# Twelve feature chunks of the second layer in pass one, with four raw buffers

## The edit

EARLY goes from 10 to 12, so chunks 10 and 11 also take part in second-layer products during pass one: 162 double chunks for 145 before, and 238 chunks in pass two for 255. The turns of pass two are then 20, 19, ... 9 and eight times 8 chunks long (before: down to 10). Native chunks are 154 for 164, all in pass one. The raw ring has four buffers in place of five. `w_sb` and `bl_sb` take over the memory of `wu_sb` and `bu_sb` and are loaded after pass one. In pass two the store of the output and the reloads of x1 and of the saved part move from position 8 of a turn to position 7. `feat` becomes a list of tensors at the same place (left out below where only its indexing changes).

```diff
-EARLY = 10
-RAW, SPLIT = 5, 2
+EARLY = 12
+RAW, SPLIT = 4, 2
-STAY_NATIVE = (11, 13, 14, 16, 17, 18)
+STAY_NATIVE = (13, 14, 16, 17, 18)
 def is_native(b, k):
-    return k in STAY_NATIVE or (1 <= k <= 8 and b <= k)
+    return k in STAY_NATIVE or (1 <= k <= 9 and b <= k)
...
-    wi_sb, wu_sb, w_sb = sb("wi_sb", [128, F]), sb("wu_sb", [128, F]), sb("w_sb", [128, F])
-    bi_sb, bu_sb, bl_sb = sb("bi_sb", [128, F]), sb("bu_sb", [128, F]), sb("bl_sb", [128, F])
+    wi_sb, wu_sb = sb("wi_sb", [128, F]), sb("wu_sb", [128, F])
+    bi_sb, bu_sb = sb("bi_sb", [128, F]), sb("bu_sb", [128, F])
+    w_sb, bl_sb = wu_sb, bu_sb
...
             def load_constants():
-                for dst, src in ((wi_sb, wi), (wu_sb, wu), (w_sb, w), (bi_sb, bi), (bu_sb, bu), (bl_sb, bl)):
+                for dst, src in ((wi_sb, wi), (wu_sb, wu), (bi_sb, bi), (bu_sb, bu)):
+                    act.dma_start(dst[:], src).then_inc(consts_loaded, 16)
+
+            def load_second_constants():
+                act.wait_ge(x_used, NB)
+                for dst, src in ((w_sb, w), (bl_sb, bl)):
                     act.dma_start(dst[:], src).then_inc(consts_loaded, 16)
...
-                if st.turn > NB and st.pos == 8:
+                if st.turn == NB and st.pos == 12:
+                    load_second_constants()
+                if st.turn > NB and st.pos == 7:
                     store_out(st.b - 1)
-                if st.p == 2 and st.pos == (st.length - 3 if st.b == 0 else 8):
+                if st.p == 2 and st.pos == (st.length - 3 if st.b == 0 else 7):
                     load_rows(st.b)
```

More of the change, by code:

```diff
@@ L155, in gnn_kernel @@
     feat_at = (nc.sbuf_base + 31) // 32 * 32
-    feat = sb("feat", [128, SLOTS, C, F], f32r)
-    feat_f32 = nc.alloc_sbuf_tensor_at("feat_f32", [128, SLOTS, C, F], f32, offset=feat_at)
+    feat = [sb(f"feat{i}", [128, C, F], f32r) for i in range(SLOTS)]
+    feat_f32 = [nc.alloc_sbuf_tensor_at(f"feat_f32_{i}", [128, C, F], f32, offset=feat_at + i * C * F * 4)
+                for i in range(SLOTS)]
     raw = sb("raw", [128, RAW, C * R])
@@ L215, in h2_target @@
     def h2_target(n):
-        return feat_f32[:, H2_LO[n]] if n < EARLY or n == NB - 1 else res
+        return feat_f32[H2_LO[n]] if n < EARLY or n == NB - 1 else res
     block = nc.Block()
@@ L237, in load_item @@
             def load_item(k):
-                sp.dma_start(feat_f32[:, ITEM_LO[k]], items[k]).then_inc(item_loaded[k], 16)
+                sp.dma_start(feat_f32[ITEM_LO[k]][:], items[k]).then_inc(item_loaded[k], 16)
             def load_h2(k):
@@ L242, in load_h2 @@
                 sp.wait_ge(chunk_used, step_at(1, NB - 1, OLD_ITEM[k]).g + 1)
-                sp.dma_start(feat_f32[:, H2_LO[k]], h2_dram[k]).then_inc(h2_loaded[k - EARLY], 16)
+                sp.dma_start(feat_f32[H2_LO[k]][:], h2_dram[k]).then_inc(h2_loaded[k - EARLY], 16)
             for st in STEPS:
@@ L284, in convert @@
                     act.wait_ge(h2_loaded[c.k - EARLY], 16)
-                nc.scalar.activation(feat[:, c.hi], feat_f32[:, c.lo], ACT.Copy).then_inc(feat_hi_ready, 1)
+                nc.scalar.activation(feat[c.hi][:], feat_f32[c.lo][:], ACT.Copy).then_inc(feat_hi_ready, 1)
             def load_constants():
-                for dst, src in ((wi_sb, wi), (wu_sb, wu), (w_sb, w), (bi_sb, bi), (bu_sb, bu), (bl_sb, bl)):
+                for dst, src in ((wi_sb, wi), (wu_sb, wu), (bi_sb, bi), (bu_sb, bu)):
[3 more added lines that the diff above has]
+                for dst, src in ((w_sb, w), (bl_sb, bl)):
                     act.dma_start(dst[:], src).then_inc(consts_loaded, 16)
@@ L405, in convert @@
                     dve.wait_ge(chunk_used, step_at(1, c.k, c.k).g + 1)
-                nc.vector.tensor_tensor(feat[:, c.lo], feat_f32[:, c.lo], feat[:, c.hi].bitcast(f32),
+                nc.vector.tensor_tensor(feat[c.lo][:], feat_f32[c.lo][:], feat[c.hi][:].bitcast(f32),
                                         ALU.subtract).then_inc(feat_lo_ready, 1)
@@ L516, in tail2 @@
                 if pos == 2:
+                    if n == 0:
+                        dve.wait_ge(consts_loaded, 16 * 6)
                     dve.wait_ge(x1_loaded, 16 * (n + 1))
@@ L548, in _ @@
                 if st.turn == 0 and st.pos == NB - 1:
-                    dve.wait_ge(consts_loaded, 16 * 6)
+                    dve.wait_ge(consts_loaded, 16 * 4)
             for pos in range(7):
@@ L573, in multiply @@
                         for t, rows in enumerate(st.rows):
-                            last = nc.tensor.matmul(out_, feat_f32[0:rows, lo, t], raw[0:rows, st.slot, t * n:t * n + n],
+                            last = nc.tensor.matmul(out_, feat_f32[lo][0:rows, t], raw[0:rows, st.slot, t * n:t * n + n],
                                                     start=opens and t == 0, stop=closes and t == st.tiles - 1)
@@ L581, in multiply @@
                     for t, rows in enumerate(st.rows):
-                        nc.tensor.matmul(out_, feat[0:rows, lo, t], high[0:rows, t * n:t * n + n],
+                        nc.tensor.matmul(out_, feat[lo][0:rows, t], high[0:rows, t * n:t * n + n],
                                          start=opens and t == 0, stop=False)
-                        last = nc.tensor.matmul(out_, feat[0:rows, hi, t], high[0:rows, t * n:t * n + n],
+                        last = nc.tensor.matmul(out_, feat[hi][0:rows, t], high[0:rows, t * n:t * n + n],
                                                 start=False, stop=False)
@@ L589, in multiply @@
                     for t, rows in enumerate(st.rows):
-                        last = nc.tensor.matmul(out_, feat[0:rows, hi, t], low[0:rows, t * n:t * n + n],
+                        last = nc.tensor.matmul(out_, feat[hi][0:rows, t], low[0:rows, t * n:t * n + n],
                                                 start=False, stop=closes and t == st.tiles - 1)
@@ L623, in tail2 @@
                 if pos == 3:
+                    if n == 0:
+                        pe.wait_ge(consts_loaded, 16 * 6)
                     pe.wait_ge(s_ready, NB + n + 1)
@@ L645, in _ @@
                 if st.turn == 0 and st.pos == NB - 1:
-                    pe.wait_ge(consts_loaded, 16 * 6)
+                    pe.wait_ge(consts_loaded, 16 * 4)
             for pos in range(4):
```

## The program it belongs to

```python
h  = relu(layernorm(x))
x1 = x + relu(adj @ (item_feat @ W_item.T + b_item) + h @ W_user.T + b_user)
h2 = relu(layernorm(x1))
d  = where(isinf(rowsum(adj) ** -0.5), 0, rowsum(adj) ** -0.5)
out = x1 + (d[:, None] * adj * d[None, :] @ h2) @ W.T + b
```

## The kernel as it stood

| what | value |
|---|---|
| time, median of 3 | 2368.87 us (2363.96 to 2370.43) |
| profiled execution, its own time | 2365.57 us |
| span of the profiled execution | 2363.7 us |
| PE busy | 2340.8 us (99%) |
| DVE busy | 2110.3 us (89%) |
| ACT busy | 1039.2 us (44%) |
| chain that ended last | PE 93%, DVE 3%, DMA 2%, ACT 1% |
| DMA | 704.57 MB, mean 298 GB/s |

### One profiled run, no edit

How to read it: one execution, slowest core, us unless ns; L and a number is a source line. 1 busy time by engine, 2 the same in 40 slices (tenths; PEclk the granted TensorE clock), 3 DMA queues, 4 the chain that set the end, 5 groups by cost and what they waited for, 6 DMA issues and landing times.

```text
span 2363.7 us, 24607 instructions
## 1 busy us (share of the span) xinstructions
PE 2340.8 (99%) x9544; PEld 1703.7 (72%) x9544; DVE 2110.3 (89%) x1719; ACT 1039.2 (44%) x847; POOL 0.7 (0%) x7
## 2 busy tenths in 40 slices
PE   8999999999999999999999999999999999999999
PEld 4555566666777777777777777778788778888887
DVE  7999999999999989899899899898888888888887
ACT  2133232333343343333333333334766666666665
POOL 0000000000000000000000000000000000000000
PEclk9999999999999999999999999999999999999999
DMA  9878777776666666676676666667999999999997
GB/s 395 328 293 305 301 263 278 284 274 258 257 258 232 262 245 230 238 260 237 240 257 233 249 248 234 252 212 261 366 390 385 384 386 380 401 390 393 387 386 288
DMA packets 117764, 704.57 MB, mean 298 GB/s; under 512 B 13072, under 2 KB 14096, under 8 KB 42512
## 3 DMA queue, kind: packets, MB, share of 16 engines
q1 hardware_dynamic: 98496, 669.48, 74.2%
q10 hardware_dynamic: 19152, 33.53, 3.9%
HBM read 685.21 MB, written 17.74 MB: 297 GB/s over the span
## 4 chain that ended last, share of the span: by engine, by line
PE 93%; DVE 3%; DMA 2%; ACT 1%; issue 1%; SPq 0%; ACTq 0%; DVEq 0%
PE s_ps L574 22%; PE s_ps L590 17%; PE s_ps L582 17%; PE s_ps L584 17%; PE part_ps L584 5%; PE part_ps L582 5%; PE part_ps L590 5%; DMA raw<-adj 2%; DVE a_lo L413 1%; DVE acc L432 1%; DMA feat_f<-items 1%; PE nat L627 1%; ACT a_hi L275 1%; PE nat L609 1%; PE nat L607 1%
## 5 line engine op out<-in xcount | busy, mean ns | idle before, releaser
L275 ACT ACTIVATE a_hi<-raw 128x2048 fp32r<-128x2048 f32 (+2 forms) x491 | 902.7, 1842 | 849.9 <-PE part_ps L584 263.2
L413 DVE TENSOR_TENSOR a_lo<-raw,a_hi 128x2048 fp32r<-128x2048 f32 (+2 forms) x491 | 1077.2, 2198 | 211.5 <-ACT a_hi L275 209.3
L432 DVE TENSOR_TENSOR acc<-acc,raw 128x2048 f32<-128x2048 f32 (+1 forms) x360 | 795.1, 2209 | 11.4 <-DVE acc L432 0.5
L582 PE MATMUL s_ps<-a_hi,feat 128*128 128x512 f32 (+2 forms) x1924 | 791.4, 413 | 2.0 <-ACT a_hi L275 2.0
L584 PE MATMUL s_ps<-a_hi,feat 128*128 128x512 f32 (+2 forms) x1924 | 737.8, 385 | 0.0
L574 PE MATMUL s_ps<-raw,feat_f 128*128 128x512 f32 (+1 forms) x1312 | 576.6, 587 | 6.3 <-DMA raw<-adj 6.3
L590 PE MATMUL s_ps<-a_lo,feat 128*128 128x512 f32 (+2 forms) x1924 | 521.7, 390 | 10.3 <-DVE a_lo L413 9.7
L582 PEld LDWEIGHTS s_ps<-a_hi,feat 128*128 128x128 f32 (+1 forms) x1924 | 361.3, 188 | 112.3 <-issue 44.7
L574 PEld LDWEIGHTS s_ps<-raw,feat_f 128*128 128x128 f32 x1312 | 248.1, 190 | 263.6 <-issue 253.9
L590 PEld LDWEIGHTS s_ps<-a_lo,feat 128*128 128x128 f32 (+1 forms) x1924 | 351.8, 188 | 112.2 <-issue 25.4
L584 PEld LDWEIGHTS s_ps<-a_hi,feat 128*128 128x128 f32 (+1 forms) x1924 | 361.7, 188 | 87.3 <-issue 23.4
(11 more groups left out here) (56 smaller groups left out, 580.4 us busy)
## 6 DMA issues: line engine op xcount, KB each, us to landing
raw<-adj SPq DMA_DIRECT2D x587, 1024.0 KB, 6.8
raw<-adj SPq DMA_DIRECT2D x38, 768.0 KB, 6.0
raw<-adj_last SPq DMA_DIRECT2D x28, 544.0 KB, 4.0
x_and_d<-x1d ACTq DMA_DIRECT2D x20, 258.0 KB, 5.0
x_in<-x_and_d ACTq DMA_DIRECT2D x20, 258.0 KB, 8.0
feat_f<-items SPq DMA_DIRECT2D x20, 256.0 KB, 9.6
x_in<-xs ACTq DMA_DIRECT2D x20, 256.0 KB, 2.9
out<-res ACTq DMA_DIRECT2D x20, 256.0 KB, 6.1
```

Source lines behind the costliest of these rows:

```text
L275: nc.scalar.activation(a_hi[:, st.s % SPLIT, 0:st.width], raw[:, st.slot, 0:st.width], ACT.Copy).then_inc(a_hi_ready, 1)
L413: nc.vector.tensor_tensor(a_lo[:, st.s % SPLIT, 0:st.width], raw[:, st.slot, 0:st.width], a_hi[:, st.s % SPLIT, 0:st.width].bitcast(f32), ...
L432: nc.vector.tensor_tensor(here, here, raw[:, st.slot, 0:st.width], ALU.add).then_inc(summed, 1)
L582: nc.tensor.matmul(out_, feat[0:rows, lo, t], high[0:rows, t * n:t * n + n], start=opens and t == 0, stop=False)
```

## On the chip

New time over old: 1.0185, so slower.

The changed kernel took 2412.06 us (median of 4 runs, 2408.11 to 2414.19) against 2368.84 us in the same comparison: a ratio of 1.0185, 95% interval 1.0171 to 1.0200, so 43 us slower.

What follows compares the result with a forecast made beforehand. The prediction took TensorE to bound both passes. Its terms summed as 2369 - 8 + 11 + 20 + 9 = 2401 us, lowered to 2393 us for sooner reloads, range 2360 to 2425.

Steps and rivals of the forecast that it cites:

- TensorE bounds both passes: Whole kernel: TensorE limits both passes; in 1900:2100 of pass two it was busy 199.86 of 200 us.
- ten native chunks fewer save 8 us: Pass one: ten native chunks become split ones, 3.52 us of TensorE each against 2.72, so about 8 us go.
- the 17 moved products cost the same in either pass: Second-layer products moved from pass two to pass one: same TensorE price, only 17 loads of 1 MB vanish.
- ScalarE's wait for res at position 7: Pass two, 11 longer turns: wait plus 1.97 us of issues delay position 8's a_hi, about 1 us each, 11 us.
- the saved part comes too late: Eight last turns: part wanted two chunks after issue, not three; about 3 us late, 2.5 taken for each, 20 us.
- the four buffers at 9 us in both passes: Both passes: raw-buffer cycle of 10.9 us, not 13.6, with small transfers a larger share of a turn's traffic: 9 us.
- reloads should land sooner with fewer raw loads queued: Reloads in pass two: fewer queued raw loads let them land sooner, so 2393 us was taken in place of 2401.

## Looking back

### Why the time rose, and where the prediction was right and wrong

The kernel is slower because, by the profiles, pass two took 48 us and pass one 6 us more than TensorE's work called for, against 8 us saved. There are two causes, and neither is the moved work: the raw ring of four buffers in place of five, and the store and reloads at position 7 of a turn in place of 8, which hold up ScalarE in the turns of pass two and bring the saved part too late in the turns of 8 chunks. The ring alone, put into the kernel before, cost 39.6 us (2405.91 against 2366.34 us); position 7 alone, put into it, 27.2 us (2393.55). They overlap. In the changed kernel with its 2412.06 us, issuing the reload of the saved part at position 3 gave 22.0 us. Computing res one position earlier on top of it gave 8.3 us by the medians, but nothing in pass two by the profiles. The fifth buffer then gave 28.2 us. The kernel with all three took 2353.60 us, 0.75% less than the kernel before in the same comparison. It leaves out four item loads and multiplies with the features of another chunk to make room for that buffer, so its output is not the wanted one; about 2 us may be owed to these loads. The fifth buffer alone gave only 13.4 us, since TensorE then idled for ScalarE where it had idled for data.

- The prediction said that TensorE bounds both passes, that ten native chunks fewer save 8 us and that the 17 moved products cost the same in either pass. That was right for the work; but in pass two of the changed kernel TensorE was no longer full (196.28 us busy of 200, before 199.86). Fifteen of them cost 2.72 us and two, of the narrow block 19, 1.51 us: 43.8 us. With all three losses gone, pass two took 672.4 us where 719.0 - 43.8 = 675.2 was to be had, and pass one 1678.5 where 1680.5 was due.
- It said that ScalarE's wait for res at position 7, and 2 us of issues behind it, hold up the next a_hi. That was right in mechanism and too small in size. It was put at 1 us in each of 11 longer turns. Position 7 alone in the kernel before cost 17.5 us in these turns (19.7 us beyond TensorE's work against 2.2), 1.6 us each, and 10.2 us in six of the others. The sum counted a late a_hi only: in one turn of that kernel, the products with a_hi began 0.7 us late, and those with a_lo another 0.5 us, since VectorE could start a_lo only behind a_hi. The three issues took 2.1 us there, and 3.1 us in one short turn of the changed kernel (0.34, 0.49 and 2.21 with the gaps). In that turn nothing of ScalarE's work began between 2276.77, the end of one a_hi, and 2281.13, just behind the last issue; the first 1.1 us of this were the wait for res. The Trainium skill, "DMA: Bandwidth & Descriptors", says in "Anatomy of one DMA — SWDGE (gpsimd) path", which follows a DMA issued by GpSimd, that DMA engines do not wait on semaphores and that any such wait is held on the issuing sequencer before dispatch. The trace agrees with that for these transfers issued by ScalarE. Its section "Issuing engines are not separate DMA queues" calls the time that a sequencer needs to start a DMA usually small beside the DMA itself. It is here too, 2.21 us against a landing 10.2 us after the start of the issue, and yet it sufficed to idle TensorE.
- It said that the saved part comes too late for the two-chunk distance of the last turns, 20 us. That was right. In the changed kernel VectorE waited for it in each of eight turns, 16.5 us in sum, and TensorE then waited 11.2 us for a_lo and had half its clock behind three of the pauses, about 5 us more. With the part issued early both were gone from these turns, and the time fell by 22.0 us, in which shorter issues at position 7 may have a share.
- It put the four buffers at 9 us in both passes. This is the term that was mis-sized: it measured 39.6 us alone and 28.2 us as the last one taken back. The forecast named the cycle of 10.9 us (four chunks at 2.72 us), and did not add up what must fit into it: a 1 MB load of pass two landed in 7.5 us (median, five buffers) or 7.1 us (four), and from the start of a_hi to the end of a_lo it is 4.25 us. With five buffers 11.8 us stand against 13.6, with four 11.4 against 10.9. So TensorE had slack for bursts before and none after. With the ring of four alone, chunks were taken as they landed: ScalarE waited 149.9 us for raw data in 600 us of pass two in place of 17.7.
- It took 8 us off the sum because reloads should land sooner with fewer raw loads queued. That was wrong. In the changed kernel the reload of x1 took 9.8 us in place of 7.7 and that of the part 10.9 in place of 9.9 (medians of 1750 to 2350 us); with the ring of four alone they took 10.7 and 12.9.

The side and the range held (2393 us forecast, 2360 to 2425), and the size was short by 19 us. The ring's term was short by that much even as the last one taken back, and the 8 us taken off were not there either. The two make 27 us; as the losses overlap, the runs do not split the rest of the difference among the other terms.

### What to carry to other kernels

Before a buffer is taken from a ring, add the landing time of a load under the traffic of that stage to the time for which its data are held, and compare the sum with buffers x step; where it does not fit with something to spare, every burst of small transfers is paid by the busiest engine. When turns get shorter, small work pinned to positions comes nearer to what it waits for: issue each reload as soon as its buffer is free, and look at what a wait of an issuing engine holds up behind it. An a_hi that comes late makes a_lo late too, and TensorE pays for both. Two losses can hide each other, so that undoing one alone shows less than it costs; only the run with both undone gave the gain that had been computed.

### What the runs showed of the hardware

The granted clock of TensorE fell to half behind some short pauses. In the changed kernel TensorE stood for 1.97 us until 2213.18 us, and then had 0.50 (1.2 GHz) for a few us, then 1.00 (2.4 GHz) again. It fell likewise behind pauses of 1.84 us (until 2317.69) and 2.96 us (until 2370.36), but not behind one of 2.79 us (until 2241.55), so the length of the pause alone does not tell. Windows: the first pause, two stretches behind it, and one behind each of the other three, all in the last eight turns (in order of time; busy us and instructions of PE, PEld, DVE, ACT, POOL; clock, DMA share, GB/s):

```profile
2209.00:2213.00 4.00, 2.21 (x10) 1.50 (x8) 2.77 (x2) 1.91 (x1) 0.00 (x0) 1.00 0.90 377
2213.40:2216.60 3.20, 3.20 (x8) 2.52 (x9) 3.17 (x3) 1.75 (x1) 0.00 (x0) 0.50 0.76 241
2217.00:2221.00 4.00, 4.00 (x23) 3.45 (x22) 2.44 (x2) 1.92 (x1) 0.00 (x0) 1.00 0.91 286
2241.60:2244.80 3.20, 3.20 (x13) 2.42 (x14) 3.17 (x3) 2.06 (x2) 0.00 (x0) 1.00 0.62 225
2319.20:2322.40 3.20, 3.20 (x9) 2.49 (x8) 3.20 (x2) 0.76 (x2) 0.00 (x0) 0.50 0.91 336
2370.40:2373.60 3.20, 3.20 (x8) 2.52 (x9) 3.17 (x3) 1.91 (x1) 0.00 (x0) 0.50 0.61 225
```

The stretch 2213.40:2216.60 of the kernel before:

```profile
2213.40:2216.60 3.20, 3.20 (x15) 2.64 (x15) 1.86 (x2) 2.10 (x2) 0.00 (x0) 1.00 0.97 347
```

It had 15 matmuls where the changed kernel had 8, so about half of 3.20 us is lost each time, on top of the pause; three times make about 5 us (an estimate from these counts), and with the part reload early there was none in those turns. PE counts as busy all the while, so the busy time hides it. And the DMA engines were 0.97 busy at 368 GB/s but 0.99 at 389 GB/s: their busy share says little of what they could still carry.
